# A fused attention and quantised feed-forward kernel: a third x1 buffer over a G buffer, and another order at the batch ends

## The edit

A third x1 buffer is added and tile g of the run (32 times the batch, plus the tile) uses buffer g modulo 3. GT0 moves from its own place to the region that the buffers of the batch loop share; the third x1 buffer overlaps it, so the first eviction of G in the second batch waits for the store of the last tile that used that buffer, tile 29. At the end of the first batch VectorE does `attend` of tile 31 before `finish` of tile 29, and `vevac(1, 0)` before `norm1` of tile 31. At the end of the second batch `finish` of tiles 29 and 30 comes after `norm1` and `quant` of tile 31 and `resid2` of tile 30, SyncE transposes tiles 30 and 31 before it stores tile 29, and the last tile's residual, LN2 and store go by halves of 512 columns.

```diff
...
         ld_q = [sem("ld_q0"), sem("ld_q1")]
         ld_res = sem("ld_res")
         xp_p, xp_a = [sem("xp_p0"), sem("xp_p1")], sem("xp_a")
-        st_out = [sem("st_out0"), sem("st_out1")]
+        st_out, st_last = [sem("st_out%d" % i) for i in range(3)], sem("st_last")
         mm_w, mm_b, mm_c = sem("mm_w"), sem("mm_b"), sem("mm_c")
         mm_v, mm_g = sem("mm_v"), sem("mm_g")
...
         VP = sb("VP", [128, NST, D], BF16)
         wqT = sb("wqT", [128, 8, D], FP8)
         b4b = sb("b4b", [128, D])
-        GT0 = sb("GT0", [128, 4, 8, 128], BF16)
         stats = sb("stats", [128, 128])
         b123 = sb("b123", [128, 24])
         b12 = sb("b12", [128, 16], BF16)
...
             b3r = sb("b3r", [128, 8, 128], BF16, p0)
             onesq = sb("onesq", [128, 128], F32, p0)
             GT1 = sb("GT1", [128, 4, 8, 128], BF16, p0)
+            GT0 = sb("GT0", [128, 4, 8, 128], BF16, p0)
             ps8 = p0.enter_context(nc.psum_tensor("ps8", [128, 8, TBW], F32))
         with ExitStack() as p2:
...
             aqb = [sb("aqb%d" % i, [128, D], BF16, p2) for i in range(2)]
             aqT = sb("aqT", [128, 8, 128], BF16, p2)
             attn = sb("attn", [128, D], F32, p2)
+            x1.append(sb("x1_2", [128, D], F32, p2))
             psS = p2.enter_context(nc.psum_tensor("psS", [128, 4, TBW], F32))
             psF = p2.enter_context(nc.psum_tensor("psF", [128, 2, TBW], F32))
             psO = p2.enter_context(nc.psum_tensor("psO", [128, 2, TBW], F32))
...
             return slice(b * S + i * 128, b * S + (i + 1) * 128)
         def nout(g):
-            return 16 * (g // 2 + 1)
+            return 16 * (g // 3 + 1)
         LAST = NST - 1
...
                 for i in range(NST + 3):
                     if 2 <= i < NST + 2:
-                        g = til(b, i - 2)
-                        e.wait_ge(v_aq, g + 1)
-                        if g:
-                            e.wait_ge(mm_f, 2 * g)
-                        e.dma_start_transpose(out=aqT[:], in_=aqb[i % 2][:]).then_inc(xp_a, 16)
+                        for j in ((i - 2,) if b + 1 < B or i < NST else
+                                  (i - 2, i - 1) if i == NST else ()):
+                            g = til(b, j)
+                            e.wait_ge(v_aq, g + 1)
+                            if g:
+                                e.wait_ge(mm_f, 2 * g)
+                            e.dma_start_transpose(out=aqT[:], in_=aqb[j % 2][:]).then_inc(xp_a, 16)
                     if i < NST:
                         g = til(b, i)
...
                         e.dma_start(out=Mb[:].rearrange("p c o -> p (c o)"), in_=mwh[128:256, :]
                                     ).then_inc(ld_m, 16)
                     if i >= 3:
-                        e.wait_ge(v_out, til(b, i - 3) + 1)
-                        e.dma_start(out=out[rows(b, i - 3), :], in_=x1[(i - 3) % 2][:]
-                                    ).then_inc(st_out[(i - 3) % 2], 16)
+                        g = til(b, i - 3)
+                        e.wait_ge(v_out, g + 1)
+                        if g < B * NST - 1:
+                            e.dma_start(out=out[rows(b, i - 3), :], in_=x1[g % 3][:]
+                                        ).then_inc(st_out[g % 3], 16)
                     if b + 1 < B and i == LAST:
                         e.dma_start(out=W34[:].rearrange("p c o -> p (c o)"), in_=mwh[0:128, :]
                                     ).then_inc(ld_w34, 16)
-            e.wait_ge(st_out[0], nout(til(B - 1, LAST - 1)))
-            e.wait_ge(st_out[1], nout(til(B - 1, LAST)))
+            e.dma_start(out=out[rows(B - 1, LAST), 0:TBW], in_=x1[g % 3][:, 0:TBW]
+                        ).then_inc(st_last, 16)
+            e.wait_ge(v_out, g + 2)
+            e.dma_start(out=out[rows(B - 1, LAST), TBW:D], in_=x1[g % 3][:, TBW:D]
+                        ).then_inc(st_last, 16)
+            for i in range(LAST - 3, LAST):
+                g = til(B - 1, i)
+                e.wait_ge(st_out[g % 3], nout(g))
+            e.wait_ge(st_last, 32)
         def tensor_program(e):
...
                 g, s = til(b, i), 64 * (i % 2)
                 e.wait_ge(mm_f, 2 * (g + 1))
                 e.wait_ge(a_x1, g + 1)
-                e.scalar_tensor_tensor(out=x1[i % 2][:], in0=psF[:, 0:2, :], scalar=st(s + 34),
-                                       op0=MUL, in1=x1[i % 2][:], op1=ADD).then_inc(v_r2, 1)
+                e.scalar_tensor_tensor(out=x1[g % 3][:], in0=psF[:, 0:2, :], scalar=st(s + 34),
+                                       op0=MUL, in1=x1[g % 3][:], op1=ADD).then_inc(v_r2, 1)
             def quant(b, i):
                 nonlocal n
...
             def finish(b, i):
                 nonlocal n
                 g, s = til(b, i), 64 * (i % 2)
-                y = x1[i % 2]
+                y = x1[g % 3]
                 e.wait_ge(v_r2, g + 1)
                 e.bn_stats(out=st(s + 36, 6), in_=y[:, 0:512]).then_inc(v_step, 1)
                 e.bn_stats(out=st(s + 42, 6), in_=y[:, 512:1024]).then_inc(v_step, 1)
...
                 e.wait_ge(v_step, n)
                 e.tensor_scalar(out=y[:], in0=y[:], scalar1=st(s + 52), scalar2=st(s + 53),
                                 op0=MUL, op1=ADD).then_inc(v_out, 1)
+            def finish_halves(b, i):
+                nonlocal n
+                g, s = til(b, i), 64 * (i % 2)
+                y = x1[g % 3]
+                e.wait_ge(a_x1, g + 1)
+                for h in range(2):
+                    hs = slice(h * TBW, (h + 1) * TBW)
+                    e.wait_ge(mm_f, 2 * g + 1 + h)
+                    e.scalar_tensor_tensor(out=y[:, hs], in0=psF[:, h, :], scalar=st(s + 34),
+                                           op0=MUL, in1=y[:, hs], op1=ADD).then_inc(v_r2, 1)
+                    e.wait_ge(v_r2, g + 1 + h)
+                    e.bn_stats(out=st(s + 36 + 6 * h, 6), in_=y[:, hs]).then_inc(v_step, 1)
+                n += 2
+                e.wait_ge(v_step, n)
+                e.bn_aggr(out=st(s + 48, 2), in_=st(s + 36, 12)).then_inc(v_var2, 1)
+                e.wait_ge(a_rstd2, g + 1)
+                e.scalar_tensor_tensor(out=st(s + 53), in0=st(s + 48), scalar=-1.0, op0=MUL,
+                                       in1=st(s + 52), op1=MUL).then_inc(v_step, 1)
+                n += 1
+                e.wait_ge(v_step, n)
+                for h in range(2):
+                    hs = slice(h * TBW, (h + 1) * TBW)
+                    e.tensor_scalar(out=y[:, hs], in0=y[:, hs], scalar1=st(s + 52),
+                                    scalar2=st(s + 53), op0=MUL, op1=ADD).then_inc(v_out, 1)
             e.memset(epsln[:], EPS_LN)
             e.memset(onesq[:], 1.0).then_inc(v_step, 1)
...
                 cevac(b)
                 e.wait_ge(v_c, b + 1)
+                e.wait_ge(st_g[0], 64 * (b + 1))
                 e.wait_ge(st_g[1], 64 * (b + 1))
                 if b == 0:
                     e.wait_ge(st_m, 32)
...
                 norm1(b, LAST - 1)
                 quant(b, LAST - 1)
                 resid2(b, LAST - 2)
-                finish(b, LAST - 2)
                 attend(b, LAST)
-                norm1(b, LAST)
                 if b + 1 < B:
+                    finish(b, LAST - 2)
                     vevac(b + 1, 0)
-                quant(b, LAST)
-                resid2(b, LAST - 1)
-                finish(b, LAST - 1)
-                if b + 1 < B:
+                    norm1(b, LAST)
+                    quant(b, LAST)
+                    resid2(b, LAST - 1)
+                    finish(b, LAST - 1)
                     vevac(b + 1, 1)
-                resid2(b, LAST)
-                finish(b, LAST)
+                    resid2(b, LAST)
+                    finish(b, LAST)
+                else:
+                    norm1(b, LAST)
+                    quant(b, LAST)
+                    resid2(b, LAST - 1)
+                    finish(b, LAST - 2)
+                    finish(b, LAST - 1)
+                    finish_halves(b, LAST)
                 if b + 1 < B:
                     for k in range(2, NTB):
                         vevac(b + 1, k)
...
             def gevac(b, k):
                 GT = (GT0, GT1)[k % 2]
+                if b and k == 0:
+                    e.wait_ge(st_out[2], nout(til(b, 0) - 3))
                 if b or k >= 2:
                     e.wait_ge(st_g[k % 2], 16 * (b * 4 + k // 2))
                 for oc in range(8):
...
                              scale=-0.5).then_inc(a_rstd1, 1)
                 e.wait_ge(v_nmr, g + 1)
                 e.wait_ge(a_rstd1, g + 1)
-                if g >= 2:
-                    e.wait_ge(st_out[i % 2], nout(g - 2))
-                e.activation(out=x1[i % 2][:], in_=attn[:], func=AF.Identity, scale=st(s + 28),
+                if g >= 3:
+                    e.wait_ge(st_out[g % 3], nout(g - 3))
+                e.activation(out=x1[g % 3][:], in_=attn[:], func=AF.Identity, scale=st(s + 28),
```

(3 more changed lines are left out.)

## What the kernel has to compute

```python
def attn(x):                                   # x: (16, 4096, 1024)
    Q, K, V = x @ W1 + b1, x @ W2 + b2, x @ W3 + b3
    scores = einsum('bse,bte->bst', Q, K) / sqrt(1024)
    return einsum('bst,bte->bse', softmax(scores), V) @ W4 + b4
def ffn(x):
    w_scale = mean(abs(weight)) + 1e-8
    w_quant = clip(round(weight / w_scale), -1, 1)
    a_scale = max(abs(x), axis=-1) + 1e-8
    a_quant = round(clip(x / a_scale * 127, -128, 127))
    return einsum('bsi,oi->bso', a_quant, w_quant) * (w_scale * a_scale / 127)
x1 = layernorm(x + attn(x))
return layernorm(x1 + ffn(x1))
```

## Where the time went without the edit

| what | value |
|---|---|
| time, median of 3 executions (lowest to highest) | 2564.85 us (2563.48 to 2827.7) |
| time of the profiled execution | 2562.09 us |
| its span on the slowest core (all cores: 2558.3 to 2560.5) | 2560.5 us |
| TensorE (PE) busy | 2517.5 us, 98% |
| VectorE (DVE) busy | 1282.5 us, 50% |
| ScalarE (ACT) busy | 483.8 us, 19% |
| DMA traffic | 229.19 MB, mean 90 GB/s |
| chain of waits that ended last | PE 95%, DVE 2%, DMA 1%, ACT 1%, issue 1% |

### Profiler output for the unedited kernel

One profiled execution on the slowest core, in us unless ns is written; L12 is line 12 of the kernel. 1 busy time (PEld: TensorE's weight loads), 2 busy tenths in 40 slices (PEclk: granted clock), 3 DMA queues, 4 the chain that ended last, 5 costly groups with the idle time before them and its releaser, 6 DMA issues.

```text
span 2560.5 us, 33291 instructions; the slowest of 8 cores (2558.3 to 2560.5 us)
## 1 busy us (share of the span) xinstructions
PE 2517.5 (98%) x12180; PEld 1145.9 (45%) x12180; DVE 1282.5 (50%) x2695; ACT 483.8 (19%) x593; POOL 70.1 (3%) x124
## 2 busy tenths in 40 slices
PE   7999999999999999999999999999999999999996
PEld 3444444444444444444444444444444444444442
DVE  2213345555555555555552213555555555555555
ACT  0032121112211112211111121221111111112111
POOL 4000000000000000000000000000000000000000
PEclk9999999999999999999999999999999999999998
DMA  9942133333333343333487003333333333333332
GB/s 161 159 157 74 59 80 79 90 91 83 83 83 83 83 84 85 84 86 83 91 170 134 34 34 78 75 85 85 83 84 89 86 89 88 88 89 83 83 79 70
DMA packets 391839, 229.19 MB, mean 90 GB/s; under 512 B 338816, under 2 KB 357248, under 8 KB 391168
## 3 DMA queue, kind: packets, MB, share of 16 engines
q1 hardware_dynamic: 355712, 168.34, 28.6%
q0 software_dynamic: 27520, 41.95, 9.3%
q10 hardware_dynamic: 8448, 16.78, 1.8%
HBM read 113.78 MB, written 54.53 MB: 66 GB/s over the span
## 4 chain that ended last, share of the span: by engine, by line
PE 95%; DVE 2%; DMA 1%; ACT 1%; issue 1%; POOL 0%; DVEq 0%; ACTq 0%; SPq 0%; POOLq 0%
PE psS L343 34%; PE psO L355 33%; PE psS L318 9%; PE psS L303 8%; PE psF L366 8%; PE ps L287 2%; DMA VP<-w 1%; PE ps L329 0%; DMA out<-x 0%; ACT Pb L728 0%; DVE x L521 0%; DVE scor L467 0%; DVE attn L554 0%; POOL VP L164 0%; DVE stats L566 0%
## 5 line engine op out<-in xcount | busy, mean ns | idle before, releaser
L343 PE MATMUL psS<-XT,qtt 128*128 128x512 bf16 x4096 | 903.9, 379 | 2.4 <-DVE csb L461 1.2
L355 PE MATMUL psO<-VP,PT 128*128 128x512 bf16 x4096 | 894.5, 379 | 0.0
L343 PEld LDWEIGHTS psS<-XT,qtt 128*128 128x128 bf16 x4096 | 400.5, 98 | 485.8 <-issue 3.5
L355 PEld LDWEIGHTS psO<-VP,PT 128*128 128x128 bf16 x4096 | 400.9, 98 | 483.2
L467 DVE TENSOR_SCALAR_CACHE_REDUCE scor<-psS,csb 128x1024 f32<-128x1024 f32 x256 | 323.7, 1281 | 280.9 <-PE psS L343 263.8
L728 ACT ACTIVATE Pb<-scor,stats 128x4096 bf16<-128x4096 f32 x64 | 237.4, 3710 | 534.9 <-DVE stats L480 534.9
L554 DVE SCALAR_TENSOR_TENSOR attn<-psO,stats,r2b 128x512 f32<-128x512 f32 x128 | 96.1, 750 | 417.7 <-PE psO L355 417.1
L366 PE MATMUL psF<-wqT,aqT 128*128 128x512 fp8e4 x1024 | 233.0, 381 | 13.6 <-DMA aqT<-aqb 13.6
L303 PE MATMUL psS<-W,XT 128*128 128x512 bf16 x1024 | 224.9, 381 | 3.4 <-DVE VP L448 3.0
L318 PE MATMUL psS<-XT,Mb 128*128 128x512 bf16 x1024 | 226.3, 382 | 1.2 <-ACT GT L698 1.2
L448 DVE TENSOR_TENSOR VP<-psS,b4b 128x512 bf16<-128x512 f32 x128 | 88.2, 691 | 243.3 <-PE psS L303 243.3
(11 more groups left out here) (72 smaller groups left out, 751.2 us busy)
## 6 DMA issues: line engine op xcount, KB each, us to landing
r2b<-xt SPq DMA_DIRECT2D x64, 512.0 KB, 4.9
out<-x SPq DMA_DIRECT2D x64, 512.0 KB, 2.8
XT<-xf POOLq DMA_DIRECT2D x16, 1024.0 KB, 44.5
gts<-GT ACTq DMA_DIRECT2D x16, 1024.0 KB, 4.6
qtt<-gts POOLq DMA_DIRECT2D x64, 256.0 KB, 2.8
x<-wt SPq DMA_DIRECT2D x16, 512.0 KB, 4.2
VP<-w3t POOLq DMA_DIRECT2D x16, 128.0 KB, 16.7
VP<-w POOLq DMA_DIRECT2D x8, 256.0 KB, 11.7
```

Of the source, the lines that this page charges most:

```text
L343: mm = e.matmul(psS[:, j % 4, :], qtt[:, i % 2, c, :], XT[:, c, j * TBW:(j + 1) * TBW], start=(c == 0), stop=(c == 7))
L355: mm = e.matmul(psO[:, h, :], PT[:, t, :], VP[:, t, h * TBW:(h + 1) * TBW], start=(t == 0), stop=(t == LAST), skip_group_check=True)
```

## Measured

New time over old: 0.9962, so close to no change.

The changed kernel took 2554.16 us (median of 7 executions, lowest 2551.92), the kernel before 2563.5 us (median of 7). The ratio is 0.9962, with a 95% interval of 0.9951 to 0.9972, so it is faster by 0.38%. In the profiled executions the median span over the cores fell from 2559.15 to 2550.0 us. In some executions of most of these kernels one die or both ran at a lower granted clock; the ratios, the traces and the table use the other executions, and the median of the kernel before on the chip of the experiments (2592.28 us) is left aside for that reason.

A forecast was written before the change was run, and what follows sets the result against it. The prediction took TensorE, busy 98% of the span, to bound the kernel. Gains of 4.7 us at the first batch's end and 5.9 us at the kernel's end, together 10.6 of 2564.85 us, gave 2554 us, range 2549 to 2561 us.

The forecast's parts named there:

- the kernel's end: After the last attention matmul: last write at 2551.6 us against 2557.52 us, 5.9 us gained, perhaps a few tenths more.
- the first batch's end: Start of the next projection: TensorE's wait for VectorE and its slower matmuls both go, 2.97 + (8.75 - 7.07) = 4.7 us.
- The store that held x1: Both ends: three x1 buffers stop an output store gating; ScalarE stood 3.78 us for one at the kernel's end.
- The order at the kernel's end: VectorE, last tile: LN1 could start at 2532.9 us instead of 2538.46 us, 5.5 us earlier.
- The halves: Last tile: splitting into halves hides little; its smaller last store may add a few tenths of a us.
- The backlog: VectorE, kernel's end: two LN2s, some 3.5 us each, stand behind tile 30's residual from 2539.5 to 2546.6 us.
- The way to slower: Second batch's first G eviction waits for tile 29's output store; landing 15 us later it would stall TensorE, 2567 us.

## Afterwards

### Why the prediction was right, and where one of its terms was not

The forecast was 2554 us, from two ends at which TensorE stands still; the kernel took 2554.16 us. The main cause of the gain is what was named: at the kernel's end VectorE and ScalarE reach the last tile earlier, so that its last matmuls begin 11.74 us after the last attention matmul instead of 17.30 us (here and below medians over the eight cores, where no core is named). That end, from the last attention matmul to the end of the span, fell by 6.14 us, from 30.82 to 24.68 us, and the first batch's end, from its last attention matmul to the first G matmul of the second batch, by 2.81 us.

That the time was hit to 0.2 us is luck. The forecast took 10.6 us off 2564.85 us, the median of three executions; seven executions have 2563.5 us, and the gain was 9.3 us. A gain put too high and a start that was too high cancelled.

**The store that held x1.** It was forecast that ScalarE's wait for an output store, 3.78 us before the last tiles, would go with a third buffer. With the third buffer alone, all orders as before, that wait is gone and the last matmuls began 3.35 us earlier.

**The order at the kernel's end.** Together with the buffer the last tile's LN1 was to start 5.5 us earlier. The last matmuls began 5.56 us earlier (17.30 to 11.74 us), of which 2.2 us came on top of the buffer alone (13.95 to 11.74 us). Emptying the last half of the accumulators, not older tiles' LN2, now stands ahead of that LN1, and from its start to the last matmuls 8.8 us pass before and after. Which part gives more is not shown: the new order there was not run with two buffers, and by the 3.4 us that LN2 of tile 29 stood ahead of it, it could alone have given as much as the buffer (an estimate).

**The first batch's end: right in mechanism, mis-sized.** A gain of 4.7 us was forecast there, and 2.81 us came (21.52 to 18.71 us). The step that failed is the sum 2.97 + (8.75 - 7.07): TensorE's wait for VectorE to empty a PSUM bank, and the slower clock of the 32 matmuls after it. It took one core's wait and clock for every core's, and left out the wait for the weights of the next projection. Another core of the same execution of the kernel before, in its timeline:

```profile
1301.65 7.07 PE L303 MATMUL psS<-W,XT 128*128 128x512 bf16 x32 [1.69 <-DMA W<-mwh]
1310.60 7.07 PE L303 MATMUL psS<-W,XT 128*128 128x512 bf16 x32 [1.88 <-DVE VP L448]
```

Here the weights came 1.69 us late, so TensorE reached the full banks later and waited for VectorE only 1.88 us, and the next 32 matmuls took 7.07 us, not 8.75. The wait for VectorE was 1.4 to 3.0 us over the cores (median 2.2 us), and four of the eight paid the slower matmuls: their stretch took 21.9 to 22.6 us, that of the other four 20.5 to 21.1 us. Nor does the wait for the weights go: it was 0.43 us on the core that the forecast was read from and is 1.5 us as the median of the changed kernel (1.83 us on its slowest core), where the stretch without it is 17.3 us on every core. The core the forecast was read from, with a short wait for the weights in both executions, fell by 4.55 us (22.51 to 17.96 us), close to the forecast.

**Either part suffices there.** The forecast named the store and VectorE's order together, and did not say that one is enough. With the buffer alone the stretch took 18.48 us, with the order at the first batch's end alone 18.36 us, with both 18.71 us: there the two parts of the change are alternatives, and the three differ only by the wait for the weights and by under 1 us of other losses on single cores.

**The halves.** Working on the last tile by halves was forecast to hide little, some 0.4 us, behind two LN2s of about 3.5 us each that would end only near the last matmul. In the changed kernel with that tile in one piece the way from the last matmul to the last write is 5.04 us, with halves 4.04 us on six of eight cores, and the smaller last store ends 0.35 us sooner after its write (3.01 to 2.66 us). The backlog was there, but it bound only where the last matmuls were quick: 4.66 us from the last of them to the last write on a core where they took 5.08 us, close to the 4.6 us of the forecast (2547.0 to 2551.6 us), which had put them at 5.21 us.

**What offset that.** The last 16 matmuls took 6.20 us as the median of the cores, 5.31 us before. So the kernel's end came out near its forecast, 6.14 us against 5.9 us and a few tenths, in part because a larger gain from the halves and these slower matmuls cancelled. Nothing ties the slower matmuls to the change: with the last tile in one piece they come after the same wait (8.3 us) and took 5.66 us, and in both kernels they spread as widely over the cores, from 5.09 to 6.54 us there and from 5.08 to 6.43 us in the changed kernel.

**The way to slower.** The first G eviction of the second batch might have waited for tile 29's store. It was released by TensorE's own matmuls (idle 1.90 us before it), 14.8 us after that store was issued (1321.38 against 1306.60 us), so the overlap of GT0 with the third buffer cost nothing.

### What to carry to other kernels

Where a wait is due to a late engine, list everything that makes it late: a store that holds a buffer and an order that puts old work first can each be enough, and then they do not add. In a kernel whose bounding engine is 98% busy, read the gain from the few stretches where it stands still, and read such a stretch on all cores, since a late load before the wait shortens the wait itself. Before the very last tile, put all work off the path behind the work that feeds the last matmuls.

### What the runs showed of the hardware that was not expected

The granted clock of TensorE after a wait differs between cores and executions. The changed kernel's last matmuls on its slowest core, in the table by windows; columns: us, busy time and instructions of TensorE, its weight loads, VectorE, ScalarE and GpSimd, granted clock, DMA share, GB/s.

```profile
2538.90:2543.10 4.20, 4.19 (x10) 1.44 (x11) 3.06 (x7) 0.50 (x2) 0.00 (x0) 0.50 0.31 125
2543.10:2545.10 2.00, 2.00 (x7) 0.64 (x5) 1.64 (x3) 0.00 (x0) 0.00 (x0) 0.72 0.41 166
```

The clock was at half, 1.2 GHz, for the first ten matmuls (4.19 us for 10), after TensorE had been idle for 8.29 us; in the kernel before, after 12.35 us of idling, all sixteen took 5.21 us on its slowest core. The Trainium skill, in "TensorE: Matmul & The Clock Gate", Part 1, says that the number of slow matmuls at a kernel's start varies from run to run. Here it is a start after a wait, and the same 16 matmuls took 5.08 to 6.43 us over the cores of one execution, which fits.

A wait of a few microseconds brought it too, but not always. At the first batch's end of the kernel before, after 2.6 to 3.0 us of waiting for VectorE on four cores, the granted clock fell below full and the next 32 matmuls took 8.75 us; after 1.4 to 1.9 us on the other four it stayed full and they took 7.07 us. One core of the first four (it waited 2.97 us), by windows: the 32 matmuls ahead of the wait, then those behind it.

```profile
1300.20:1307.30 7.10, 7.07 (x32) 3.04 (x32) 6.36 (x14) 0.00 (x0) 0.89 (x1) 1.00 0.91 278
1310.20:1313.60 3.40, 3.35 (x11) 1.37 (x12) 2.38 (x4) 1.24 (x1) 0.00 (x0) 0.69 1.10 138
1313.60:1319.00 5.40, 5.40 (x23) 2.31 (x22) 1.38 (x2) 0.00 (x0) 0.00 (x0) 0.88 0.50 76
```

Halving the last store's bytes, from 512 to 256 KB, shortened the time from the last write to the end only from 3.01 to 2.66 us. The other half was issued 0.46 us earlier (2548.78 and 2549.24 us), so part of it may still have been under way; no run has a store of 256 KB by itself. The Trainium skill, in "DMA: Bandwidth & Descriptors", section "Anatomy of one DMA — SWDGE (gpsimd) path", has a fixed part of about 2.0 us in each DMA on GpSimd's path, whatever its size; these stores are issued by SyncE, for which that figure is not meant, and agree only in that most of the time did not go when the bytes were halved.
